# Expert kernel on one core: x on the head's queue, a seventh expert chunk before the row store, another fetch order, products in the gap

### What does this kernel compute?

```python
# layer 0: a mixture of experts, 32 experts of width 128, 6 of them for each token
xf = bias[subj] + einsum('bct,bcd->bdt', x, w0[subj])
scores = sigmoid(xf @ gate_w.T)            # best 4 of 8 groups, then best 6 experts
w = scores[idx] / sum(scores[idx]) * 2.5
y = sum_e c[:, e] * (silu(xf @ w11[e].T) * (xf @ w33[e].T)) @ w22[e].T
x = x + y + (silu(xf @ sw1.T) * (xf @ sw3.T)) @ sw2.T        # shared expert
# layer 1: Hadamard transform, rounding to 8 bits, ternary weights
xc = einsum('bct,bcd->bdt', x, w1[subj])
h = square(relu(act_quant(fwht(xc)) @ weight_quant(w_up).T))
x = x + act_quant(fwht(h)) @ weight_quant(w_down).T
```

### Which lines change?

Transfers: x goes out on SyncE's queue behind head_s, no longer on ScalarE's; 28 experts are queued before the row store instead of 24. Fetches: the early list holds ranks 0 and 1 of all tiles, rank 2 of tiles 0 to 5 (before: 0 to 3), rank 3 of tiles 0 and 1, and ranks 4 and 5 of tile 0 (before: rank 4 of tiles 0 and 1); rank 5 gets a mark too; the early rows beyond the 24th wait for the ternary weights, since they go into another tile. VectorE adds rank 2 of two tiles ahead of the pipeline (before: four) and the rest two tiles ahead in it. TensorE runs 10 instead of 9 products of a constant at the start, and 28 such products (128x512, into an unused bank) after the last step's down product. ScalarE does the shared expert's last silu ahead of the first copy of weights.

```diff
+GAP_PRODUCTS = 28
-RANKS = 5
-HEAD_PRODUCTS = 9
+RANKS = TOPK
+HEAD_PRODUCTS = 10
 ADDED = 3
-HALF = 4
+HALF = 2
...
-        early_rows = [(i, k) for k in range(ADDED) for i in range(NT if k < ADDED - 1 else HALF)]
-        early_rows += [(i, k) for k in range(ADDED, RANKS) for i in range(2)]
+        early_rows = [(i, k) for k in range(ADDED) for i in range(NT if k < ADDED - 1 else NT - 2)]
+        early_rows += [(0, ADDED), (1, ADDED)] + [(0, k) for k in range(ADDED + 1, TOPK)]
...
-        W_FIRST = 6 * WCHUNK
+        W_FIRST = 7 * WCHUNK
...
             sp.dma_start(head_s[:, :], head).then_inc(head_in, 16)
+            sp.dma_start(X[:, 0:4, :], x[:, 0:4, :]).then_inc(x_in[0], 16)
             sp.dma_start(cst[:, 0:C_HAD], consts[:, 0:C_HAD]).then_inc(ident_in, 16)
+            sp.dma_start(X[:, 4:8, :], x[:, 4:8, :]).then_inc(x_in[1], 16)
             sp.dma_start(gate_s[:, :, :], gate).then_inc(gate_in, 16)
...
             for n, (i, k) in enumerate(early_rows):
-                pool.wait_ge(gu_ready, (SPARE + n + E + 1) // 2)
+                if n < RING_ROWS:
+                    pool.wait_ge(gu_ready, (SPARE + n + E + 1) // 2)
+                else:
+                    pool.wait_ge(tern_ready, 4)
                 pool.wait_ge(stored, steps[n])
                 fetch_rows(i, k)
...
+            keep_clocked(GAP_PRODUCTS)
             pe.wait_ge(y_copied, STEPS)
             for j in range(NT + 4):
...
-            for n in range(2):
-                A.dma_start(X[:, n * 4:n * 4 + 4, :], x[:, n * 4:n * 4 + 4, :]).then_inc(x_in[n], 16)
...
             es = looked_up(mybir.EngineType.Activation, 0, 0, LOOKUP, E - 1)
+            sh_silu(7)
             act.wait_ge(w_in, 16 * (E // WCHUNK))
             copy_w(0, es)
-            sh_silu(7)
             copy_in(0)
...
-                if HALF <= j + 1 < NT:
-                    link(add_row(j + 1, ADDED - 1))
+                if j + HALF < NT:
+                    link(add_row(j + HALF, ADDED - 1))
```

### What does the profiler show before the change?

How to read it: one execution, slowest core, us unless ns; L and a number is a source line. 1 busy time by engine, 2 the same in 40 slices (tenths; PEclk the granted TensorE clock), 3 DMA queues, 4 the chain that set the end, 5 groups by cost and what they waited for, 6 DMA issues and landing times.

```text
span 239.5 us, 4645 instructions
## 1 busy us (share of the span) xinstructions
PE 214.8 (90%) x1482; PEld 189.4 (79%) x1482; DVE 138.8 (58%) x466; ACT 118.7 (50%) x231; POOL 97.0 (40%) x111
## 2 busy tenths in 40 slices
PE   5899989968999999999999999999627989999852
PEld 1799878847999999899999999999405777888641
DVE  1524799841556744435445556676780377888771
ACT  0225415326666666566665545784100457667742
POOL 1200020277776656654103040777587777400000
PEclk9559999999999999999999999999955799999996
DMA  6999949944669889997853853576723333300011
GB/s 196 406 402 402 400 185 322 382 129 120 161 199 281 262 261 301 302 295 263 257 172 117 262 172 119 152 218 197 242 67 98 106 105 109 110 25 25 22 44 47
DMA packets 23736, 47.51 MB, mean 198 GB/s; under 512 B 2976, under 2 KB 15520, under 8 KB 23456
## 3 DMA queue, kind: packets, MB, share of 16 engines
q1 hardware_dynamic: 18816, 32.78, 39.1%
q0 software_dynamic: 4608, 13.38, 20.3%
q10 hardware_dynamic: 288, 1.05, 1.4%
HBM read 34.61 MB, written 17.83 MB: 219 GB/s over the span
## 4 chain that ended last, share of the span: by engine, by line
PE 79%; DVE 9%; DMA 4%; issue 3%; ACT 2%; POOL 1%; ACTq 1%; DVEq 0%; POOLq 0%; SPq 0%
PE ps L530 29%; PE ps L539 14%; PE ps L520 4%; PE ps L594 4%; PE ps L620 4%; PE ps L577 4%; PE ps L439 3%; PE ps L377 3%; PE ps L385 2%; PE ps L448 2%; PE ps L585 2%; DMA head_s<-in_head 2%; PE ps L611 1%; PE ps L406 1%; PE ps L474 1%
## 5 line engine op out<-in xcount | busy, mean ns | idle before, releaser
L530 PE MATMUL ps<-xgT_area,wt_area 128*128 x632 | 77.3, 275 | 1.3 <-ACT xgT_area L691 1.3
L530 PEld LDWEIGHTS ps<-xgT_area,wt_area 128*128 128x128 f32 x632 | 75.0, 192 | 2.6 <-issue 1.8
L320 POOL DMA_INDIRECT xg_area<-xf_rows,slot_token x48 | 45.7, 952 | 35.4 <-DVE w_col L994 12.4
L682 ACT COPY wt_area<-W 128x512 f32 x79 | 44.9, 619 | 4.0 <-DMA W<-in_experts 2.9
L999 DVE TENSOR_TENSOR h<-sg,ps 128x256 f32<-128x256 f32 (+1 forms) x40 | 16.7, 418 | 41.9 <-ACT sg L696 41.7
L539 PE MATMUL ps<-W,h 128*128 x158 | 40.7, 380 | 0.0
L334 POOL DMA_INDIRECT xgT_area<-y_rows,fetch x24 | 24.6, 1024 | 37.0 <-SPq L271 24.0
L1008 DVE TENSOR_SCALAR y_area<-ps,w_col 128x256 f32<-128x256 f32 x79 | 34.5, 479 | 5.4 <-PE ps L539 0.5
L539 PEld LDWEIGHTS ps<-W,h 128*128 128x128 f32 x158 | 27.0, 191 | 2.3 <-issue 0.3
L696 ACT ACTIVATE sg<-ps 128x256 f32<-128x256 f32 (+1 forms) x40 | 15.3, 382 | 21.7 <-PE ps L530 21.6
L691 ACT COPY xgT_area<-ps 128x512 f32<-128x512 f32 x24 | 14.1, 587 | 23.9 <-PE ps L520 23.9
(11 more groups left out here) (161 smaller groups left out, 289.0 us busy)
## 6 DMA issues: line engine op xcount, KB each, us to landing
W<-in_experts SPq DMA_DIRECT2D x8, 1536.0 KB, 15.6
y_rows<-y_area SPq DMA_DIRECT2D x39, 256.0 KB, 3.2
y_rows<-in_experts SPq DMA_DIRECT2D x16, 320.0 KB, 4.7
xf_rows<-xgT_area SPq DMA_DIRECT2D x1, 1152.0 KB, 5.7
X<-in_x ACTq DMA_DIRECT2D x2, 512.0 KB, 5.6
out<-X SPq DMA_DIRECT2D x8, 128.0 KB, 1.7
W<-in_experts SPq DMA_DIRECT2D x1, 768.0 KB, 7.4
xg_area<-xf_rows,slot_token POOLq DMA_INDIRECT x48, 3.8
```

Of the source, the lines that this page charges most:

```text
L320: nc.gpsimd.indirect_dma_start(xg[:, s % XR, t, :], None, xf_dram, bass.IndirectOffsetOnAxis(slot_token[:, 2 * s + t:2 * s + t + 1], 0)).t ...
L530: mm = T.matmul(halfbank(2 + s % 2)[:, t, c * P:(c + 1) * P], w_now[:, s % 2, t, at:at + INTER], xgT[:, bass.ds(xs[t], 1), k, :], start=(k ...
L682: ins = A.copy(w_now[:, s % 2, t, :], W[:, bass.ds(es[t], 1), 0:KD * 2 * INTER].rearrange("p a c -> p (a c)"))
```

### How long did it take before?

| what | before |
|---|---|
| time, median of 3 (lowest to highest) | 241.83 us (239.91 to 242.75) |
| profiled execution: its own time | 241.32 us |
| profiled execution: span | 239.5 us |
| mean granted TensorE clock | 0.942 |
| TensorE busy | 214.8 us, 90% |
| VectorE / ScalarE / GpSimd busy | 138.8 / 118.7 / 97.0 us |
| chain of waits: TensorE / VectorE / DMA | 79% / 9% / 4% |
| W<-in_experts, 8 chunks, 1536 KB each | 15.6 us from issue to landing (median) |
| xf_rows<-xgT_area, 1152 KB | 5.7 us from issue to landing |
| X<-in_x, 2 transfers, 512 KB each, ScalarE's queue | 5.6 us from issue to landing |

### Did it help?

Run time went down by 4.8%.

| what | before | after |
|---|---|---|
| time, median (lowest to highest) | 242.29 us (239.91 to 242.84, 4 runs) | 230.25 us (230.03 to 230.66, 4 runs) |
| profiled execution: its own time | 241.32 us | 230.66 us |
| profiled execution: span | 239.5 us | 228.8 us |
| mean granted TensorE clock | 0.942 | 0.997 |
| TensorE busy | 214.8 us, 90% | 213.4 us, 93% |

The ratio is 0.9523 (95% interval 0.9456 to 0.9590): faster by about 4.8%, 12.0 us between the medians and 10.7 us between the two spans. Executions of one and the same kernel differ here by up to 3.8%, so a ratio is taken over those within 1.5% of their kernel's fastest, and where it matters the mean granted clock is given beside a time.

A forecast was written before the change was run, and what follows sets the result against it. The head and the gap after the last expert step were taken to set the end, TensorE running unbroken between them: 241.83 - 4.2 (head) - 3 (gap) = 234.6 us, range 231.5 to 239.

The forecast's parts named there:

- both stretches: The head, up to the first expert step (4.2 us gained), and the gap from last expert step to layer 2's first tile (3 us).
- two clock terms: Gains from TensorE's clock staying up: 3 us in the head, about 2 us in the gap.
- TensorE starts sooner: Head: with x queued behind head_s, landing near 3.5 us, the first real product starts near 4.7, not 6.40: 1.7 us gained.
- Clock in the head: Head: a shorter pause mostly keeps the clock up; of about 8 us at half clock 4 could go, 3 counted.
- Experts' transfer: Head: all the same bytes must pass and the first weight copy already waited 2.90 us for experts: 0.5 us taken off.
- Seventh chunk: Head: four more experts ahead of the row store fill the idle queue; no gain of its own counted.
- Tile 0's last row: Gap: no longer behind another tile's row and the 2.45 us fetch, its sum comes near 179, not 180.05: 1 us gained.
- 28 products: Gap: they hold the clock, so 4.45 us of work at 0.50 and the sums before it shrink by about 2 us.
- The rival: Clock falls in head and gap anyway, store delays gathers, slow fetches delay tile 0's last row: 243.5 us; no separate chance given.

### Why the time came out lower than predicted

The main cause of the 12.0 us is TensorE's clock. The kernel before leaves TensorE idle in three places: for head_s (1.96 us), for the shared expert's last silu (1.72 us) and for tile 0's rows after the steps (4.59 and 1.65 us). Behind the first and in the third its granted clock falls to 0.50, which is 1.2 GHz. After the change all three pauses are shorter or filled and the clock is 1.00 in both stretches; the mean granted clock went from 0.942 to 0.997. Of the 10.7 us between the two spans, 6.9 lie where the same work now runs at 1.00: from TensorE's first real product to the shared expert's first products it takes 14.05 us instead of 17.82 (TensorE is busy for 12.98 us of it instead of 17.21), and from tile 0's last sum to tile 1's first product 5.54 us instead of 8.67 (busy 4.19 instead of 7.23). With the products in the gap left out, the clock there was 0.50 again and the second stretch took 8.77 us. By the Trainium skill (TensorE: Matmul & The Clock Gate, "The HAM clock gate"), low clock is the default state and activity releases it; the trace agrees in direction, with 0.50 behind two of the three pauses and 1.00 once they are filled.

The prediction said 234.6 us, range 231.5 to 239; measured were 230.25 us. It named both stretches and the right direction. What failed is the size of its two clock terms (5 us counted, 6.9 measured) and a term that it left out without a reason, the silu's new place (1.6 us). Step by step:

- **TensorE starts sooner: 1.7 us, from 6.40 to near 4.7.** head_s landed even sooner than estimated (used at 2.77, not 3.5 us), but the ten constant products, 0.45 us each, held TensorE until 5.23. It gave 1.2 us. The Trainium skill (DMA: Bandwidth & Descriptors, "Issuing engines are not separate DMA queues") has it that transfers of several issuing engines interleave on the same 16 DMA engines; the trace agrees: with x behind it on one queue head_s took 2.0 us to land, beside x 4.5 us.
- **Clock in the head: 3 us, of about 8 us at half clock.** Too small: 3.8 us were gained behind the start. Read in windows of 1 us, the kernel before was at 0.50 from near 7.1 to near 17.4 us, over 10 us and not 8. That this comes with x behind head_s was shown from both sides: with x alone moved in the kernel before, the clock stayed at 1.00 to 45 us and the shared expert's products started 4.93 us sooner; with x alone put back in the changed kernel, one run fell to 0.50 and took 239.95 us, while another took 231.15 us. With nine constant products instead of ten the head kept its clock, and the kernel took 230.97 us.
- **Experts' transfer: 0.5 us lost.** This is about right, but the sum left out the silu beside it. The first copy of weights started 4.25 us sooner while the head had gained 4.94, so the transfer cost 0.7 us. From that copy to the first step it took 2.74 us instead of 4.36, a gain of 1.6 us: the silu no longer stands behind the copy, and TensorE waits 0.61 us for its result instead of 1.72. Together the stretch gained 0.93 us. With x alone moved and the silu left behind the copy, the head's 4.93 us shrank to 2.45 us at the first step: ScalarE waited until 46.27 us for the last experts, TensorE idled 2.83 us and its clock fell. That all of this is the silu's doing was read from the chain of waits and by ruling out the other parts; it was not run alone.
- **Seventh chunk: fills an idle queue.** Not seen in the trace: with the head sooner the rows are ready while the sixth chunk is still under way. With 24 experts ahead again the steps started at 48.28 us and the best run took 230.28 us, but the median was 232.19 us at lower clocks, so its part stays open.
- **Tile 0's last row: 1 us.** It was 1.7 us: the sum starts 6.55 us behind the steps' end instead of 8.29 us.
- **28 products: 2 us.** It was 3.1 us behind the sum; the forecast worked from 4.45 us of work in one window and the sums ahead of it, but TensorE was busy for 7.23 us between the two marks. Without the products the kernel took 234.21 us. With the old fetch order beside the products, the clock could still fall: the runs took 231.89 to 237.97 us.

Added up from the traces: 4.94 + 0.93 - 0.48 + 1.74 + 3.13 + 0.44 = 10.7 us. The 0.48 us are the steps' own loss (117.8 us instead of 117.3). TensorE waited for gathered rows there (0.39 and 0.27 us), and the first gather waited for the row store; but with nine constant products, and with the gap's products left out, the first gather waited for that store too and the steps took 117.3 us, so the cause of the 0.48 us stays open. The other 1.3 us to the medians' 12.0 are the spread between executions: the profiled one of before was 1.0 us under its median, that of after 0.4 us over.

The rival, that the clock falls all the same and the store behind 28 experts delays the gathers (243.5 us), did not come about in the four runs of the changed kernel, though half of it is there: the store took 12.7 us to land, and the first gather waited for it until 42.18 us, where it started at 40.55 us with 24 experts ahead. In one run with the old fetch order, which leaves the head as it is, this chain was there as a whole: the store took 14.5 us, TensorE waited 1.83 us for the first rows, its clock fell, and the steps ended 2.5 us later.

### What carries over to other kernels?

Size a clock term from the work that lies on the path at the low clock, between two marks, and not from the mean. The kernel before lacks 13.9 us by its mean (239.5 us times 0.058), but 6.9 us came back; TensorE was idle in part of the slow time (busy for 1.22 us of the 5 from 175 to 180 us). Nor does the mean rank its runs: of the 24 taken beside the experiments, eight had a mean clock of 0.967 and took 239.65 to 243.22 us, six of them over 242, while the ten at 0.944 or 0.945 took 240.56 to 241.17 us. A pause should be removed from end to end: products of a constant that stop before the awaited data lands, or a head sped up into a transfer that a list's next entry waits for, leave a shorter pause in which the clock still falls in some executions. Even with products and order in place, one run (with x back on ScalarE's queue) fell to 0.50 in the gap behind waits of about 0.6 us each. And in every in-order list ask what stands behind a wait without needing it; a neutral order can become the bottleneck once its neighbours are faster.

### What was not expected of the hardware?

- The clock column reads 1.00 from the start, yet the first products ran at half speed. This is the window 0 to 5 us of the kernel after:

```profile
0.00:5.00 5.00, 4.01 (x10) 1.54 (x11) 1.85 (x5) 0.00 (x0) 0.79 (x10) 1.00 0.57 130
```

The ten 128x512 products at the start took 4.45 us, 0.45 us each; the 28 same ones in the gap took 6.21 us, 0.22 us each. At the start of this trace the duration of a known product tells the clock, and the column does not.
- One binary at different clocks: with x put back on ScalarE's queue the same kernel took 231.15 us and 239.95 us; the kernel as changed stayed within 0.63 us in four runs, the kernel before within 2.93 us in four.
- The first fetch that began beside VectorE's adds took 2.45 us in the kernel before, 2.24 us with x alone moved and 2.55 us with the old order and the products; those behind it took 1.0 to 1.2 us. The long ones had waited for the last store and began 1.0 to 1.3 us after the adds did; in the new order the longest took 1.21 us in the kernel after, and 1.37 us with x on ScalarE's queue. What makes that one slow was not tested.
